# Ranges of targets at a step of 125 edges, their arithmetic behind the key tops, and a last sum on VectorE

## The chip, the cores and the metric

The kernel runs on one core of one Trainium2 chip. The metric is device time in microseconds (us): 1844.26 is the median of three runs of the kernel before (1841.1 to 1844.3). Lower is better.

## The reference

1250 nodes with 512 features go through one layer of a graph transformer. All arithmetic is in f32. Cut to what matters:

```
xn = layernorm(x)
# 1. graph attention, 4 heads of 512: 41250 edges (src, dst), sorted by dst
q, k, v = (xn @ W + b).reshape(n, 4, 512) for W in (Wq, Wk, Wv)
alpha = (q[dst] * k[src]).sum(-1) / sqrt(512)
attn  = softmax of alpha over the edges of one dst
gnn   = layernorm(x_attn @ Wlin + blin + x_attn[:, :512])
        with x_attn = sum over edges of attn * v[src]  +  xn @ Wskip + bskip
# 2. linear attention, 8 heads of 64: q, k, v = split(layernorm(xn) * gamma @ w_qkv.T)
k = softmax(k, over the nodes); q = softmax(q, over the 64 features) / 8
mix = layernorm(((k.T @ v) applied to q) @ w_out.T)
h = x + gnn + mix
# 3. mixture of 32 experts, top 2, 98 slots an expert
o   = relu(slots @ W1 + b1) @ W2 + b2            # per expert
out = h + sum over the two chosen of weight * o
```

An edge can occur more than once, so the kernel makes a matrix of counts, counts[target, source], and attends densely, with each probability times its count.

## The kernel before

The kernel is a row of stages with a barrier between them, in this order: `stage_norm` (line 290), `stage_mix` (line 1896, with a first block for keys, values and the context, and a second for the queries), `stage_count` (line 476), `stage_fold`, `stage_attend`, `stage_tail` and `stage_experts` (line 2297). Within a stage every engine has its own program, written out by hand; an engine executes its program in order and waits on semaphores that the others raise.

**Counting.** The 41250 edges are cut into 330 *steps* of 125 edges (one edge a partition), and three steps make a *block* of 375; there are 110 blocks. `stage_count` goes over 20 *windows* of 64 targets. For a window it multiplies, for each step, a one-hot matrix of the targets with one of the sources and adds them up in PSUM. The edges are sorted by target, so a window needs only a range of blocks. Work is done in *turns* of two blocks (`SETS = 2`, six steps). In each turn VectorE makes two target matrices (line 542) and five source matrices (line 544), ScalarE makes the sixth (lines 560 and 564), and TensorE runs twelve matmuls (line 602, two halves for each step). `windows` does the first turn of a window in straight code and the others in a loop `Fori(now, until, SETS)` whose bounds come from a register.

**The ranges.** Which blocks a window needs is worked out on the chip. `make_codes` (line 188) reduces each block's targets to a minimum and a maximum, `turn` (line 201) has TensorE spread these two columns of 110 over 20 partitions, `copy_codes` (line 216) copies them to SBUF, and `make_spans` (line 228) compares them with the window's bounds and gets for each of 20 windows a first block and a last. The range is then widened to an even number of blocks and at least four. It is a chain of some 20 small VectorE instructions; line 246 is one of them, a multiplication of the block numbers by a constant:

```
self.link(dve, dve.tensor_scalar(self.over[:, 0, :], self.block_no[:, :], float(SETS), None, ALU.mult))
```

`make_spans` is the first that VectorE does in the first block of `stage_mix`. Behind it come `top(0)`, `top(1)`, `turn(0)`, `top(2)`, `turn(1)`, `top(3)`, `turn(2)`, `turn(3)`. A `top(f)` (lines 1987 and 1990) takes the keys of 128 features out of PSUM, scales them, and finds their maximum over the nodes; ScalarE then takes the exponential (line 1946). A `turn(f)` (line 1997) copies the transposed exponentials from PSUM to SBUF. ScalarE's order is two exponentials, five rows of values (line 1953), two exponentials, five rows. TensorE's order is keys 0 and 1 (line 2049), values 0 to 4 (line 2072), transposition 0 (line 2057), keys 2, transposition 1, keys 3, values 5 to 9. The values have two banks in PSUM, so value 2 waits until ScalarE has taken value 0. In the same block GpSimd clears two tiles and then makes the 20 tables of target numbers, `dst_no`, with one iota each (line 185). SP issues the transfers that clear memory, and then moves the finished ranges to one partition (line 258); the block ends when these have landed.

**The end.** In `stage_experts` each expert's rows are added by an indirect, accumulating transfer (line 2379, GpSimd's queue) to one of two arrays in DRAM: `acc_rows` for the even experts, `acc_odd` for the odd ones. Expert 31 goes to `acc_rows` too, behind expert 30. When all odd experts but this one have landed, SP copies `acc_odd` to the output (line 2365). When everything has landed, GpSimd adds `acc_rows` to the output by an accumulating transfer from DRAM to DRAM (line 2385), and waits for it.

Of the kernel before, what the change touches and what calls it, by code (L numbers as in the profile page):

```python
# [20 lines left out]
P = 128  # L21
# [20 lines left out]
SETS = 2  # L42
MID = SIDES * N // 2
SHIFT = 128
# [79 lines left out]
class Edges:  # L124


    def __init__(self, b, src, dst):
        self.src, self.dst = src, dst
        self.col = b.sb("g_col", [TOK, SUB * (SHIFT + SETS)])
        self.code = b.sb("g_code", [TOK, SUB * (SHIFT + SETS)], F16)  # L130
        self.side_no = b.sb("g_side_no", [TOK, SIDE], F16)
        self.span_row = b.sb("g_span_row", [1, NW], I32)
        self.dst_no = b.sb("g_dst_no", [TOK, NW, P, SUB], F16)

    def open_spans(self, tmp):
        self.block_no = tmp.sb("g_block_no", [NW, NEB])
        self.window = tmp.sb("g_window", [NW, 2])
        self.reach_row = tmp.sb("g_reach_row", [NW, 2 * NEB])
        self.over = tmp.sb("g_over", [NW, 2, NEB])
        self.at = tmp.sb("g_at", [NW, 2, NEB])  # L140
        self.span = tmp.sb("g_span", [NW, 2])
        self.blocks = tmp.sb("g_blocks", [NW, 2])
        self.span_int = tmp.sb("g_span_int", [NW, 1], I32)

    def open(self, tmp):
        self.raw = tmp.sb("g_raw", [NEB, 2, EB], I32)
        self.row = tmp.sb("g_row", [NEB, 2, EB])
        self.upper = tmp.sb("g_upper", [NEB, EB])
        self.code_row = tmp.sb("g_code_row", [NEB, 2, EB])
        self.reach = tmp.sb("g_reach", [NEB, 2])  # L150
        self.turn_bank = [tmp.ps(f"g_turn{w}", [P, 512]) for w in range(2)]
        self.reach_bank = tmp.ps("g_reach_bank", [P, 512])
# [22 lines left out]
    def make_iotas(self, pool):  # L175
        pool.iota(self.window[:, :], [[WIN - 1, 2]], base=0, channel_multiplier=WIN,
                  allow_small_or_imprecise_dtypes=True).then_inc(self.iota_ready, 1)
        pool.iota(self.block_no[:, :], [[1, NEB]], base=0, channel_multiplier=0,
                  allow_small_or_imprecise_dtypes=True).then_inc(self.iota_ready, 1)
        pool.iota(self.side_no[:, :], [[1, SIDE]], base=0, channel_multiplier=0,  # L180
                  allow_small_or_imprecise_dtypes=True).then_inc(self.iota_ready, 1)
# [7 lines left out]
    def make_codes(self, dve):  # L189
# [3 lines left out]
        dve.tensor_reduce(self.reach[:, 0:1], self.row[:, 1, :], AX.X, ALU.min).then_inc(self.reach_ready, 1)  # L193
        dve.tensor_reduce(self.reach[:, 1:2], self.row[:, 1, :], AX.X, ALU.max).then_inc(self.reach_ready, 1)
# [33 lines left out]
    def make_spans(self, dve):  # L228
        dve.wait_ge(self.reach_copied, 1)
        dve.wait_ge(self.iota_ready, 2)  # L230

        dve.tensor_scalar(self.over[:, 0, :], self.reach_row[:, 0:NEB], self.window[:, 1:2], None, ALU.is_le)
        self.link(dve, dve.tensor_scalar(self.over[:, 1, :], self.reach_row[:, NEB:2 * NEB], self.window[:, 0:1], None,
                                         ALU.is_ge))
        self.link(dve, dve.tensor_tensor(self.over[:, 0, :], self.over[:, 0, :], self.over[:, 1, :], ALU.mult))

        dve.scalar_tensor_tensor(self.at[:, 0, :], self.block_no[:, :], -float(NEB - 2 * SETS), self.over[:, 0, :], ALU.add, ALU.mult)
        self.link(dve, dve.scalar_tensor_tensor(self.at[:, 1, :], self.block_no[:, :], 1.0, self.over[:, 0, :], ALU.add, ALU.mult))
        dve.tensor_reduce(self.span[:, 0:1], self.at[:, 0, :], AX.X, ALU.min)
        self.link(dve, dve.tensor_reduce(self.span[:, 1:2], self.at[:, 1, :], AX.X, ALU.max))  # L240
        self.link(dve, dve.tensor_scalar(self.span[:, 0:1], self.span[:, 0:1], 0.0, float(NEB - 2 * SETS), ALU.min, ALU.add))
        self.link(dve, dve.scalar_tensor_tensor(self.span[:, 1:2], self.span[:, 0:1], 2.0 * SETS, self.span[:, 1:2], ALU.add, ALU.max))

        blocks, most = self.blocks[:, 0:1], self.blocks[:, 1:2]
        self.link(dve, dve.tensor_tensor(blocks, self.span[:, 1:2], self.span[:, 0:1], ALU.subtract))
        self.link(dve, dve.tensor_scalar(self.over[:, 0, :], self.block_no[:, :], float(SETS), None, ALU.mult))
        self.link(dve, dve.tensor_scalar(self.over[:, 0, :], self.over[:, 0, :], blocks, None, ALU.is_lt))
        self.link(dve, dve.tensor_reduce(blocks, self.over[:, 0, :], AX.X, ALU.add))
        self.link(dve, dve.tensor_scalar(blocks, blocks, float(SETS), None, ALU.mult))
        self.link(dve, dve.tensor_scalar(most, blocks, -1.0, float(NEB), ALU.mult, ALU.add))  # L250
        self.link(dve, dve.tensor_tensor(self.span[:, 0:1], self.span[:, 0:1], most, ALU.min))
        self.link(dve, dve.tensor_tensor(self.span[:, 1:2], self.span[:, 0:1], blocks, ALU.add))
# [37 lines left out]
def stage_norm(nc, x, edges, ident, xnT, xrow, inputs):  # L290
# [4 lines left out]
    with ExitStack() as ctx:  # L295
# [13 lines left out]
        gamma_bank = b.ps("n_gamma_bank", [P, 512])  # L309
        x_loaded = [b.sem(f"n_x_loaded{g}") for g in range(NG)]  # L310
# [132 lines left out]
        def _(pe):  # L443
# [27 lines left out]
            turn(0, DC)  # L471
            edges.turn(pe, ident)
# [3 lines left out]
def stage_count(nc, edges, counts, fold_inputs):  # L476
# [3 lines left out]
    with ExitStack() as ctx:  # L480
# [17 lines left out]
        def span(engine, w):  # L498
            both = engine.value_load(edges.span_row[0:1, w:w + 1], min_val=2 * SETS * SHIFT, max_val=NEB * SHIFT + NEB - 2 * SETS)
            return both & (SHIFT - 1), both >> 7  # L500

        def windows(engine, start, block, end, between=lambda w: None):
# [31 lines left out]
        def _(dve):  # L534
# [4 lines left out]
            def hot(w, r, ring, opens):  # L539
                dve.wait_ge(hot_used, serial)  # L540
                codes = edges.code[:, bass.ds(r * SUB, SUB)].unsqueeze(1).to_broadcast([TOK, P, SUB])
                dve.tensor_tensor(dst_hot[:, ring, :, :], edges.dst_no[:, w, :, :], codes, ALU.is_equal)
                for k in range(SUB - 1 if ring == SETS - 1 else SUB):
                    dve.tensor_scalar(src_hot[:, ring, k, :], edges.side_no[:, :], edges.col[:, bass.ds(r * SUB + k, 1)], None,  # L544
# [6 lines left out]
        def _(act):  # L551
# [1344 lines left out]
def stage_mix(nc, xrow, xnT, edges, ident, inputs, mixed, mixed_norm, slots_in, acc_rows, acc_odd):  # L1896
# [6 lines left out]
    with ExitStack() as ctx:  # L1903
# [74 lines left out]
        def _(dve):  # L1978
# [43 lines left out]
            edges.make_spans(dve)  # L2022
# [5 lines left out]
            top(3)  # L2028
            turn(2)
# [267 lines left out]
def stage_experts(nc, join, slots_in, acc_rows, acc_odd, inputs, ident, out_rows):  # L2297

    E, RING = EXPERTS, inputs.RING
    with ExitStack() as ctx:  # L2300
# [27 lines left out]
        copied = b.sem("e_copied")  # L2328
        added = b.sem("e_added")
# [14 lines left out]


        @block.sync
        def _(sp):
# [7 lines left out]
            with sp.Fori(0, E // RING - 1) as i:  # L2355
                for k in range(RING):
# [92 lines left out]
        def _(dve):  # L2449
# [183 lines left out]
```

## Time and profile before

| what | value |
|---|---|
| median of three runs | 1844.26 us (1841.1 to 1844.3) |
| the profiled execution's own time | 1841.22 us |
| its span | 1839.5 us |
| TensorE matmul busy | 1628.3 us (89%) |
| TensorE weight load busy | 1348.1 us (73%) |
| VectorE busy | 1050.0 us (57%) |
| ScalarE busy | 591.9 us (32%) |
| GpSimd busy | 188.0 us (10%) |
| mean granted TensorE clock | 0.949 of full speed |

PE is TensorE's matmul, PEld its weight load, DVE VectorE, ACT ScalarE, POOL GpSimd, SP SyncE. A busy share is an average over all stages, and a stage can have another limit than the whole. The stages lie in the span like this: norm from 0 to 45, the first block of mix from 45 to 165, its second block up to 235, counting from 235 to 402, folding and attention up to about 1566, experts from there to the end.

### The profile page before, as it was taken

The numbers are of one execution on the slowest core, as the hardware profiler recorded it, in microseconds if no ns is written. First come the engines' busy times: TensorE is split into PE (matmuls) and PEld (weight loads), VectorE is DVE, ScalarE is ACT, GpSimd is POOL, SyncE is SP. The second block draws the span as 40 slices with busy tenths as digits, with TensorE's granted clock in tenths as the row PEclk, the third lists the DMA queues.
The fourth block names the chain that finished last, engine by engine and source line by source line (L and its number), as shares of the span: only waits on it lengthen the run. The fifth ranks groups of instructions, "written<-read, shape, count | busy, mean of one in ns | idle before, by whom it ended". The sixth has DMA issues, their size and how long they took to land. (4 is left out here: it accounts for less than half of the span.)

```text
span 1839.5 us, 26004 instructions
## 1 busy us (share of the span) xinstructions
PE 1628.3 (89%) x8978; PEld 1348.1 (73%) x8978; DVE 1050.0 (57%) x2262; ACT 591.9 (32%) x1024; POOL 188.0 (10%) x183
## 2 busy tenths in 40 slices
PE   4488979979999799999999999999999883899993
PEld 3366734448888589888889888998898773788882
DVE  7924689985553255545544554555467765455551
ACT  3022267763332022212211221122133322455551
POOL 0800000000000044410000000000100112122121
PEclk9789989989999999999999999999999986899997
DMA  5600140004442143312011210111110217799995
GB/s 155 206 1 6 45 152 22 19 18 172 171 171 92 56 131 92 95 53 89 22 42 47 70 48 31 53 49 36 40 59 27 71 60 268 245 332 331 335 320 129
DMA packets 97811, 200.40 MB, mean 109 GB/s; under 512 B 5757, under 2 KB 8573, under 8 KB 97685
## 3 DMA queue, kind: packets, MB, share of 16 engines
q1 hardware_dynamic: 75758, 150.53, 24.4%
q0 software_dynamic: 8592, 22.45, 5.2%
q10 hardware_dynamic: 13399, 26.64, 4.2%
q8 instruction: 34, 0.56, 0.1%
q14 instruction: 28, 0.23, 0.0%
HBM read 148.94 MB, written 55.77 MB: 111 GB/s over the span
## 5 line engine op out<-in xcount | busy, mean ns | idle before, releaser
L602 PE MATMUL c_acc<-c_src_hot,c_dst_hot 125*128 125x313 bf16 x852 | 145.3, 306 | 21.9 <-DVE c_src_hot L544 16.6
L1608 ACT ACTIVATE a_score<-a_score,a_shift 125x1254 f32<-125x1254 f32 x40 | 53.8, 1346 | 301.2 <-DVE a_shift L1702 301.2
L602 PEld LDWEIGHTS c_acc<-c_src_hot,c_dst_hot 125*128 125x128 bf16 x852 | 69.6, 106 | 94.7 <-DVE c_src_hot L544 68.8
L2464 DVE TENSOR_TENSOR e_down_lo<-e_weights,e_down_hi 128x512 fp32r<-128x512 f32 x128 | 79.9, 687 | 81.6 <-ACT e_down_hi L2411 81.5
L2524 PEld LDWEIGHTS e_mid_bank<-e_rows_t,e_weights 128*128 128x128 f32 x1024 | 122.1, 196 | 3.7 <-ACT e_rows_t L2394 0.2
L2524 PE MATMUL e_mid_bank<-e_rows_t,e_weights 128*128 128x98 f32 x1024 | 121.7, 279 | 0.0
L544 DVE TENSOR_SCALAR c_src_hot<-g_side_no,g_col 125x625 bf16<-125x625 f16 x355 | 116.6, 381 | 0.0
L1806 PE MATMUL a_bank_c<-xnT_hi,a_query_w_hi 128*128 (+1 forms) x320 | 94.7, 296 | 8.6 <-DVE a_query_w_lo L1668 8.6
L1806 PE MATMUL a_bank_c<-xnT_lo,a_query_w_hi 128*128 (+1 forms) x320 | 92.7, 290 | 0.0
L1806 PE MATMUL a_bank_c<-xnT_hi,a_query_w_lo 128*128 (+1 forms) x320 | 92.4, 289 | 0.0
L1847 PE MATMUL a_bank_a<-a_value_hi,a_prob_t_hi 125*125 125x512 f32 x200 | 81.1, 406 | 0.0
L1847 PE MATMUL a_bank_b<-a_value_hi,a_prob_t_hi 125*125 125x512 f32 x200 | 80.4, 402 | 0.0
L1847 PE MATMUL a_bank_b<-a_value_lo,a_prob_t_hi 125*125 125x512 f32 x200 | 79.9, 400 | 0.0
L1847 PE MATMUL a_bank_a<-a_value_lo,a_prob_t_hi 125*125 125x512 f32 x200 | 79.6, 398 | 0.0
L1847 PE MATMUL a_bank_b<-a_value_hi,a_prob_t_lo 125*125 125x512 f32 x200 | 79.4, 397 | 0.0
L1847 PE MATMUL a_bank_a<-a_value_hi,a_prob_t_lo 125*125 125x512 f32 x200 | 79.4, 397 | 0.0
L1707 DVE SCALAR_TENSOR_TENSOR a_score<-a_count,a_score 125x1254 f32<-125x1254 uint16 x40 | 59.5, 1489 | 21.8 <-ACT a_score L1608 21.8
L1806 PEld LDWEIGHTS a_bank_c<-xnT_hi,a_query_w_hi 128*128 128x128 f32 x320 | 64.4, 201 | 9.0 <-DVE a_query_w_lo L1668 9.0
L1724 DVE SCALAR_TENSOR_TENSOR a_hold<-a_bank_b,a_inv_den,a_hold 125x512 f32<-125x512 f32 x18 | 13.5, 751 | 99.4 <-PE a_bank_b L1847 99.4
L2411 ACT ACTIVATE e_down_hi<-e_weights 128x512 fp32r<-128x512 f32 x128 | 69.6, 617 | 0.0
L1696 DVE SCALAR_TENSOR_TENSOR a_score<-a_no_edge,row_shift,a_bank_a 125x1254 f32<-125x1254 bf16 x20 | 30.4, 1521 | 67.2 <-PE a_bank_a L1829 67.2
L560 ACT ACTIVATE c_apart<-g_side_no,g_col 125x625 f16<-125x625 f16 x71 | 58.3, 821 | 27.0 <-ACT c_src_hot L564 22.6
(403 smaller groups left out, 4015.7 us busy)
## 6 DMA issues: line engine op xcount, KB each, us to landing
e_weights<-in_L_ffn_W SPq DMA_DIRECT2D x64, 1024.0 KB, 14.2
a_count<-counts_dram SPq DMA_DIRECT2D x40, 305.2 KB
a_hold<-hidden_dram ACTq DMA_DIRECT2D x18, 500.0 KB
hidden_dram<-a_hold ACTq DMA_DIRECT2D x15, 500.0 KB
slots_in_dram<-m_zero_rows SPq DMA_DIRECT2D x1, 6296.5 KB
e_rows<-slots_in_dram SPq DMA_DIRECT2D x32, 196.8 KB
f_query_raw<-in_L_gnn_Wq SPq DMA_DIRECT2D x4, 1024.0 KB
f_key_raw<-in_L_gnn_Wk SPq DMA_DIRECT2D x4, 1024.0 KB, 7.4
```

The costliest lines, as they stand in the source:

```text
L544: dve.tensor_scalar(src_hot[:, ring, k, :], edges.side_no[:, :], edges.col[:, bass.ds(r * SUB + k, 1)], None, ALU.is_equal).then_inc(hot_r ...
L560: act.activation(apart[:, :], edges.side_no[:, :], ACT.Abs, bias=edges.col[:, bass.ds(r * SUB + (SUB - 1), 1)], scale=-1.0).then_inc(apart ...
L602: ins = pe.matmul(acc[w % 2][:, i, 0:cols.stop - cols.start], dst_hot[:, ring, :, k], src_hot[:, ring, k, cols], start=opens and k == 0, s ...
L1608: act.activation(score[t][:, :], score[t][:, :], ACT.Exp, bias=shift[:, t:t + 1], scale=SCALE).then_inc(exp_done, 1)
L1696: dve.scalar_tensor_tensor(score[t][:, :].rearrange("p (b n) -> p b n", b=NB), no_edge[:, :].rearrange("p (b n) -> p b n", b=NB), row_shif ...
L1707: dve.scalar_tensor_tensor(score[t][:, :], count[t][:, :], 1.0, score[t][:, :], ALU.mult, ALU.mult, accum_out=den[:, t:t + 1]).then_inc(we ...
L1724: dve.scalar_tensor_tensor(held[:, t, :], bank[0:TOK, 0, :], inv_den[:, t:t + 1], held[:, t, :], ALU.mult, ALU.add).then_inc(added, 1)
L1806: ins = pe.matmul(half(bank_c, m), query_w[x][:, c, P * m:P * (m + 1)], xnT[y][:, c, bass.ds(g * GRP, GRP)], start=(c == 0 and n == 0), st ...
L1847: ins = pe.matmul(pair[t][0:TOK, 0, :], prob_t[x][:, s, TOK * t:TOK * (t + 1)], value[y][:, s, :], start=(s == 0 and n == 0), stop=(s == N ...
L2411: act.activation(down_t[k % 2][0][:, c, :], down[k][:, c, :], ACT.Copy).then_inc(down_hi, 1)
L2464: ins = dve.tensor_tensor(down_t[k % 2][1][:, c, :], down[k][:, c, :], down_t[k % 2][0][:, c, :].bitcast(F32), ALU.subtract)
L2524: ins = pe.matmul(mid_bank[k % 2][:, CAP * h:CAP * (h + 1)], up[k][:, c, P * h:P * (h + 1)], rows_t[k % 2][:, c, :], start=(c == 0), stop= ...
```

## The change

- **Ranges in steps.** Minimum and maximum are taken for each of the 330 steps instead of each of the 110 blocks, and a range begins and ends at a step. It is still widened to whole turns of six steps (`TURN`), at least two. To spread six columns of 110 instead of two, TensorE does six small matmuls, into two banks; VectorE copies them with two instructions instead of one. The tiles of `make_spans` are 330 wide instead of 110.
- **`make_spans` moves** from ahead of `top(0)` to behind `top(3)`.
- **The last sum.** Expert 31 goes to `acc_odd`. The copy on SP and the accumulating transfer on GpSimd go. In their place SP loads both arrays into SBUF, in three pieces (2048, 2048 and 904 columns of 128 partitions) into tiles that held expert weights; the even pieces when expert 30 has landed, the odd ones when expert 31 has. VectorE adds each pair, and SP stores each sum.

```
+TURN = SETS * SUB
-SHIFT = 128
+SHIFT_BITS = 9
+SHIFT = 1 << SHIFT_BITS
...
-        dve.tensor_reduce(self.reach[:, 0:1], self.row[:, 1, :], AX.X, ALU.min).then_inc(self.reach_ready, 1)
-        dve.tensor_reduce(self.reach[:, 1:2], self.row[:, 1, :], AX.X, ALU.max).then_inc(self.reach_ready, 1)
+        targets = self.row[:, 1, :].rearrange("r (k e) -> r k e", k=SUB)
+        dve.tensor_reduce(self.reach[:, 0, :], targets, AX.X, ALU.min).then_inc(self.reach_ready, 1)
+        dve.tensor_reduce(self.reach[:, 1, :], targets, AX.X, ALU.max).then_inc(self.reach_ready, 1)
...
         for w in range(2):
-            ins = pe.matmul(self.reach_bank[0:NW, NEB * w:NEB * (w + 1)],
-                            self.reach[:, w:w + 1].to_broadcast([NEB, NW]), ident[0:NEB, 0:NEB],
-                            start=True, stop=True)
+            for k in range(SUB):
+                ins = pe.matmul(self.reach_banks[w][0:NW, NEB * k:NEB * (k + 1)],
+                                self.reach[:, w, k:k + 1].to_broadcast([NEB, NW]), ident[0:NEB, 0:NEB],
+                                start=True, stop=True)
...
-        dve.tensor_copy(self.reach_row[:, :], self.reach_bank[0:NW, 0:2 * NEB]).then_inc(self.reach_copied, 1)
+        for w in range(2):
+            dve.tensor_copy(self.reach_row[:, w, :].rearrange("q (r k) -> q r k", k=SUB),
+                            self.reach_banks[w][0:NW, 0:STEPS].rearrange("q (k r) -> q r k", k=SUB)).then_inc(self.reach_copied, 1)
...
-        self.link(dve, dve.tensor_scalar(self.over[:, 0, :], self.block_no[:, :], float(SETS), None, ALU.mult))
+        self.link(dve, dve.tensor_scalar(self.over[:, 0, :], self.step_no[:, :], float(TURN), None, ALU.mult))
...
                 for ring in range(SETS):
-                    block(w, first + ring, ring, ring == 0)
-                now, until = first + SETS, stop
+                    block(w, first + SUB * ring, ring, ring == 0)
+                now, until = first + TURN, stop
...
-                with engine.Fori(now, until, SETS) as r:
+                with engine.Fori(now, until, TURN) as r:
                     for ring in range(SETS):
-                        block(w, r + ring, ring, False)
+                        block(w, r + SUB * ring, ring, False)
...
-                codes = edges.code[:, bass.ds(r * SUB, SUB)].unsqueeze(1).to_broadcast([TOK, P, SUB])
+                codes = edges.code[:, bass.ds(r, SUB)].unsqueeze(1).to_broadcast([TOK, P, SUB])
...
+            pe.wait_ge(gamma_ready, 1)
             edges.turn(pe, ident)
...
-            edges.make_spans(dve)
             top(0)
             top(1)
             turn(0)
             top(2)
             turn(1)
             top(3)
+            edges.make_spans(dve)
             turn(2)
             turn(3)
...
-            sp.wait_ge(scattered[1], 16 * (E // 2 - 1))
-            sp.dma_start(out_rows.rearrange("n c -> (n c)").rearrange("(q m) -> q m", q=16),
-                         acc_odd[0:N, :].rearrange("n c -> (n c)").rearrange("(q m) -> q m", q=16)).then_inc(copied, 16)
+            sp.wait_ge(mid_done, E)
+            sp.wait_ge(scattered[0], 16 * (E // 2))
+            for c, (cols, even, odd) in enumerate(pieces):
+                sp.dma_start(even, flat(acc_rows)[:, cols]).then_inc(even_loaded[c], 16)
+            sp.wait_ge(down_ready, E)
+            sp.wait_ge(scattered[1], 16 * (E // 2))
+            for c, (cols, even, odd) in enumerate(pieces):
+                sp.dma_start(odd, flat(acc_odd)[:, cols]).then_inc(odd_loaded[c], 16)
+            for c, (cols, even, odd) in enumerate(pieces):
+                sp.wait_ge(summed, c + 1)
+                sp.dma_start(flat(out_rows)[:, cols], even).then_inc(stored[c], 16)
+            for c in range(len(pieces)):
+                sp.wait_ge(stored[c], 16)
...
-                if e == E - 1:
-                    pool.wait_ge(scattered[0], 16 * (E // 2))
                 pool.indirect_dma_start(
-                    out=(acc_rows if e == E - 1 else (acc_rows, acc_odd)[e % 2])[:, :],
+                    out=(acc_rows, acc_odd)[e % 2][:, :],
...
-            pool.wait_ge(copied, 16)
-            pool.wait_ge(scattered[1], 16 * (E // 2))
-            pool.dma_start(out_rows.rearrange("n c -> (n c)").rearrange("(q m) -> q m", m=2000),
-                           acc_rows[0:N, :].rearrange("n c -> (n c)").rearrange("(q m) -> q m", m=2000),
-                           accum_op=ALU.add, max_dma_last_dim=8000).then_inc(added, 16)
-            pool.wait_ge(added, 16)
...
+            for c, (cols, even, odd) in enumerate(pieces):
+                dve.wait_ge(even_loaded[c], 16)
+                dve.wait_ge(odd_loaded[c], 16)
+                dve.tensor_tensor(even, even, odd, ALU.add).then_inc(summed, 1)
```

## Rows read from the trace of the kernel before

**Rows 1.** Stretches: length, busy of PE, PEld, DVE, ACT, POOL; clock, DMA share, GB/s

```profile
100.00:200.00 100.00, 88.18 (x460) 72.50 (x459) 41.74 (x71) 23.74 (x43) 0.00 (x0) 0.98 0.03 10
...
900.00:1000.00 100.00, 100.00 (x571) 91.24 (x570) 51.40 (x80) 20.05 (x30) 0.00 (x0) 1.00 0.13 44
```

**Rows 2.** The same view, 75 to 85 us

```profile
75.00:85.00 10.00, 0.00 (x0) 0.00 (x0) 10.00 (x1) 0.00 (x0) 10.00 (x6) 0.50 0.39 133
```

**Rows 3.** Timeline of VectorE: start, duration, instruction, [idle before and releaser]

```profile
46.98 0.25 DVE L240 TENSOR_REDUCE g_span<-g_at 20x1 f32<-20x110 f32 x1
...
47.80 37.74 DVE L246 TENSOR_SCALAR g_over<-g_block_no 20x110 f32<-20x110 f32 x1
...
86.88 0.15 DVE L253 SCALAR_TENSOR_TENSOR g_span_int<-g_span 20x1 int32<-20x1 f32 x1
...
89.87 1.51 DVE L1987 TENSOR_TENSOR m_key_exp<-m_key_bank,m_scale_row 128x1000 f32<-128x1000 f32 x2
```

**Rows 4.** Timeline of GpSimd, the last 14 of its 20 iotas

```profile
58.96 26.51 POOL L185 IOTA g_dst_no<- 125x384 f16 x14
```

**Rows 5.** Timeline of TensorE, ScalarE and VectorE in the first block of mix

```profile
59.20 0.39 PE L2072 MATMUL m_row_bank<-m_wt_v_hi,xnT_hi 128*125 128x512 f32 x1
...
94.24 1.24 ACT L1953 ACTIVATE xrow<-m_row_bank,m_scale 125x512 f32<-125x512 f32 x2
...
94.96 0.79 PE L2072 MATMUL m_row_bank<-m_wt_v_hi,xnT_hi 128*125 128x512 f32 x1 [30.02 <-ACT xrow L1953]
...
106.61 1.55 DVE L1997 COPY m_shared<-m_key_bank 125x1024 f32<-125x1024 f32 x2 [13.74 <-PE m_key_bank L2057]
108.22 0.84 PE L2049 MATMUL m_key_bank<-xnT_hi,m_wt_k_hi 128*128 128x500 f32 x3 [1.65 <-DVE m_shared L1997]
...
119.92 1.41 PE L2049 MATMUL m_key_bank<-xnT_hi,m_wt_k_hi 128*128 128x500 f32 x3 [3.48 <-DVE m_shared L1997]
```

**Rows 6.** Timelines of GpSimd and VectorE where both work, in attention

```profile
656.98 1.29 POOL L1551 TENSOR_TENSOR a_base_row<-a_base_row,a_vec 125x512 f32<-125x512 f32 x1
...
657.48 0.69 DVE L1786 TENSOR_TENSOR a_value_sum<-a_bank_a,value_bias 125x512 f32<-125x512 f32 x1 [0.25 <-PE a_bank_a L1879]
658.87 1.32 DVE L1790 TENSOR_TENSOR a_value_lo<-a_value_sum,a_value_hi 125x512 fp32r<-125x512 f32 x1 [0.70 <-ACT a_value_hi L1648]
```

**Rows 7.** Timeline of the norm stage around the copies of the ranges

```profile
18.81 0.92 PE L205 MATMUL g_reach_bank<-ident,g_reach 110*20 110x110 f32 x4
...
24.60 0.37 DVE L218 COPY g_reach_row<-g_reach_bank 20x220 f32<-20x220 f32 x1
...
24.89 0.48 DVE L224 COPY g_col<-g_turn 125x330 f32<-125x330 f32 x1
...
31.43 3.31 PE L458 MATMUL n_bank<-ident,xrow 125*128 125x125 f32 x16 [8.65 <-DVE m_wt_k_lo L393]
```

**Rows 8.** Counting: one group of instructions by line, then two starts of blocks

```profile
L544 DVE TENSOR_SCALAR c_src_hot<-g_side_no,g_col 125x625 bf16<-125x625 f16 x355 | 116.6, 381 | 0.0
...
305.74 0.42 DVE L542 TENSOR_TENSOR c_dst_hot<-g_dst_no,g_code 125x384 bf16<-125x384 f16 x1
...
307.88 0.42 DVE L542 TENSOR_TENSOR c_dst_hot<-g_dst_no,g_code 125x384 bf16<-125x384 f16 x1
```

**Rows 9.** The end: chain of waits, us to landing of transfers, stretch 1809 to 1813

```profile
1806.56 8.91 DMA acc_dram<-e_out,e_tags
...
1816.28 4.48 DMA acc_dram<-e_out,e_tags
...
1821.33 1.03 POOL out L2385
...
out<-acc_odd_dram SPq DMA_DIRECT2D x1, 2500.0 KB, 10.2
out<-acc_dram POOLq DMA_DIRECT2D x1, 2500.0 KB, 15.0
...
1809.00:1813.00 4.00, 0.00 (x0) 0.00 (x0) 0.00 (x0) 0.64 (x1) 0.00 (x0) 0.96 0.96 321
```

More of the change, by code:

```diff
@@ L128, in __init__ @@
         self.src, self.dst = src, dst
[L129 to L130 removed]
+        self.col = b.sb("g_col", [TOK, SHIFT + 2 * TURN])
+        self.code = b.sb("g_code", [TOK, SHIFT + 2 * TURN], F16)
         self.side_no = b.sb("g_side_no", [TOK, SIDE], F16)
@@ L135, in open_spans @@
     def open_spans(self, tmp):
-        self.block_no = tmp.sb("g_block_no", [NW, NEB])
+        self.step_no = tmp.sb("g_step_no", [NW, STEPS])
         self.window = tmp.sb("g_window", [NW, 2])
-        self.reach_row = tmp.sb("g_reach_row", [NW, 2 * NEB])
-        self.over = tmp.sb("g_over", [NW, 2, NEB])
-        self.at = tmp.sb("g_at", [NW, 2, NEB])
+        self.reach_row = tmp.sb("g_reach_row", [NW, 2, STEPS])
+        self.over = tmp.sb("g_over", [NW, 2, STEPS])
+        self.at = tmp.sb("g_at", [NW, 2, STEPS])
         self.span = tmp.sb("g_span", [NW, 2])
-        self.blocks = tmp.sb("g_blocks", [NW, 2])
+        self.steps = tmp.sb("g_steps", [NW, 2])
         self.span_int = tmp.sb("g_span_int", [NW, 1], I32)
@@ L177, in make_iotas @@
                   allow_small_or_imprecise_dtypes=True).then_inc(self.iota_ready, 1)
-        pool.iota(self.block_no[:, :], [[1, NEB]], base=0, channel_multiplier=0,
+        pool.iota(self.step_no[:, :], [[1, STEPS]], base=0, channel_multiplier=0,
                   allow_small_or_imprecise_dtypes=True).then_inc(self.iota_ready, 1)
@@ L234, in make_spans @@
+        self.link(dve, dve.tensor_scalar(self.over[:, 1, :], self.reach_row[:, 1, :], self.window[:, 0:1], None,
                                          ALU.is_ge))
         self.link(dve, dve.tensor_tensor(self.over[:, 0, :], self.over[:, 0, :], self.over[:, 1, :], ALU.mult))
-        dve.scalar_tensor_tensor(self.at[:, 0, :], self.block_no[:, :], -float(NEB - 2 * SETS), self.over[:, 0, :], ALU.add, ALU.mult)
-        self.link(dve, dve.scalar_tensor_tensor(self.at[:, 1, :], self.block_no[:, :], 1.0, self.over[:, 0, :], ALU.add, ALU.mult))
+        dve.scalar_tensor_tensor(self.at[:, 0, :], self.step_no[:, :], -float(STEPS - 2 * TURN), self.over[:, 0, :], ALU.add, ALU.mult)
@@ L239, in make_spans @@
+        self.link(dve, dve.scalar_tensor_tensor(self.at[:, 1, :], self.step_no[:, :], 1.0, self.over[:, 0, :], ALU.add, ALU.mult))
         dve.tensor_reduce(self.span[:, 0:1], self.at[:, 0, :], AX.X, ALU.min)
         self.link(dve, dve.tensor_reduce(self.span[:, 1:2], self.at[:, 1, :], AX.X, ALU.max))
-        self.link(dve, dve.tensor_scalar(self.span[:, 0:1], self.span[:, 0:1], 0.0, float(NEB - 2 * SETS), ALU.min, ALU.add))
-        self.link(dve, dve.scalar_tensor_tensor(self.span[:, 1:2], self.span[:, 0:1], 2.0 * SETS, self.span[:, 1:2], ALU.add, ALU.max))
@@ L250, in make_spans @@
-        self.link(dve, dve.tensor_scalar(most, blocks, -1.0, float(NEB), ALU.mult, ALU.add))
+        self.link(dve, dve.tensor_scalar(self.span[:, 0:1], self.span[:, 0:1], 0.0, float(STEPS - 2 * TURN), ALU.min, ALU.add))
+        self.link(dve, dve.scalar_tensor_tensor(self.span[:, 1:2], self.span[:, 0:1], 2.0 * TURN, self.span[:, 1:2], ALU.add, ALU.max))
+        steps, most = self.steps[:, 0:1], self.steps[:, 1:2]
+        self.link(dve, dve.tensor_tensor(steps, self.span[:, 1:2], self.span[:, 0:1], ALU.subtract))
@@ L251, in make_spans @@
+        self.link(dve, dve.tensor_scalar(self.over[:, 0, :], self.step_no[:, :], float(TURN), None, ALU.mult))
+        self.link(dve, dve.tensor_scalar(self.over[:, 0, :], self.over[:, 0, :], steps, None, ALU.is_lt))
+        self.link(dve, dve.tensor_reduce(steps, self.over[:, 0, :], AX.X, ALU.add))
+        self.link(dve, dve.tensor_scalar(steps, steps, float(TURN), None, ALU.mult))
+        self.link(dve, dve.tensor_scalar(most, steps, -1.0, float(STEPS), ALU.mult, ALU.add))
         self.link(dve, dve.tensor_tensor(self.span[:, 0:1], self.span[:, 0:1], most, ALU.min))
-        self.link(dve, dve.tensor_tensor(self.span[:, 1:2], self.span[:, 0:1], blocks, ALU.add))
+        self.link(dve, dve.tensor_tensor(self.span[:, 1:2], self.span[:, 0:1], steps, ALU.add))
@@ L498, in span @@
         def span(engine, w):
-            both = engine.value_load(edges.span_row[0:1, w:w + 1], min_val=2 * SETS * SHIFT, max_val=NEB * SHIFT + NEB - 2 * SETS)
-            return both & (SHIFT - 1), both >> 7
+            both = engine.value_load(edges.span_row[0:1, w:w + 1], min_val=2 * TURN * SHIFT,
+                                     max_val=STEPS * SHIFT + STEPS - 2 * TURN)
+            return both & (SHIFT - 1), both >> SHIFT_BITS
         def windows(engine, start, block, end, between=lambda w: None):
@@ L2327, in stage_experts @@
         scattered = [b.sem(f"e_scattered{i}") for i in range(2)]
-        copied = b.sem("e_copied")
-        added = b.sem("e_added")
+        even_loaded = [b.sem(f"e_even_loaded{c}") for c in range(3)]
+        odd_loaded = [b.sem(f"e_odd_loaded{c}") for c in range(3)]
+        stored = [b.sem(f"e_stored{c}") for c in range(3)]
+        summed = b.sem("e_summed")
         turned = b.sem("e_turned")
@@ L2340, in stage_experts, with flat @@
         block = ctx.enter_context(nc.Block())
+        def flat(dram):
+            return dram[0:N, :].rearrange("n c -> (n c)").rearrange("(p m) -> p m", p=P)
+        PIECE = DC * D
+        pieces = []
+        for c in range(3):
+            cols = slice(PIECE * c, min(PIECE * (c + 1), N * D // P))
+            pieces.append((cols, *(w[c][:, :, :].rearrange("p c n -> p (c n)")[:, 0:cols.stop - cols.start] for w in (up, down))))
         @block.sync
```

19 lines of the change are left out of this document (7 added, 12 removed).

## The prediction

> **What bounds the kernel now.** I read first the stretches of 100 us, to see which engine fills each stage. Where attention runs, TensorE is busy all the time at full clock, 100.00 of 100 us at 1.00 [rows 1]; nothing of the change lies there, and that part is only moved. The change touches four places ahead of it and behind it, and each has a limit of its own.
>
> The largest shows when the stretches are cut finer. From 75 to 85 us TensorE and ScalarE do nothing, while VectorE and GpSimd are both busy throughout [rows 2]. The timeline of VectorE says with what: one instruction, line 246, 20x110 numbers times a constant, takes 37.74 us from 47.80, so it ends at 85.54 [rows 3]. The timeline of GpSimd gives the reason: its 20 iotas for `dst_no` run without a gap, and the last ends at 58.96 + 26.51 = 85.47 [rows 4]. So VectorE's instruction stood until GpSimd let it go. What queues behind it is `top(0)`, and through it everything: no maximum, so no exponential on ScalarE, so ScalarE does not come to its first row of values (94.24), so TensorE, which has done values 0 and 1, waits 30.02 us for a free bank [rows 5]. That wait is on the path that sets the end, since TensorE runs on from there nearly without a gap.
>
> In counting, VectorE is the limit. A turn of two blocks takes it 307.88 - 305.74 = 2.14 us, with one instruction directly behind the other [rows 8]. At the end, the last two scatters land one after the other, at 1806.56 + 8.91 = 1815.47 and 1816.28 + 4.48 = 1820.76, and the accumulating transfer issued at 1821.33 lands 15.0 us later, at 1836.3 [rows 9]; the span ends at 1839.5.
>
> **The change part by part.** The sum is made against the profiled execution's own 1841.2 us, which is 3.0 below the median of the runs and level with the lowest.
>
> *The move of `make_spans`.* With it gone from the head, VectorE does `top(0)` when keys 0 are done and `top(1)` when keys 1 are, about 59.3 (values 0 start at 59.20 [rows 5]). Before, from the end of the ranges (87.03) to ScalarE's first row (94.24) two tops and two exponentials took 7.2 us, and a top is 2.84 of it (87.03 to 89.87) [rows 3, 5]. So from keys 1 to the first row it is 7.2 - 2.84 = 4.4 us: the row starts at 63.7, takes half of 1.24, and is done at 64.3. TensorE is through values 1 at 94.96 - 30.02 = 64.94 [rows 5]. It need not wait, and the 30.0 us go whole. What is late next is TensorE's own work.
>
> A little more goes with them. In the idle stretch the granted clock is 0.50, the level of 1.2 GHz [rows 2], and the first matmul behind it took 0.79 us against 0.39 for the same one at 59.20 [rows 5]. Between 94.96 and the copy at 106.61 lie 11.65 us; three values at (64.94 - 59.20)/2 = 2.87 are 8.6, and the other 3.05 are a transposition and the slow start. I take 2.0 for the slow start, with 0 and 3 as ends. The move is worth 32.0 us.
>
> *Is VectorE stopped again?* The iotas still run until 85.47, and now other instructions of VectorE fall beside them: two tops and the copy of `turn(0)`, which comes at 106.61 - 32.0 = 74.6. The tops are a product with one operand from PSUM, and a maximum. A reduction ran beside the iotas in 0.25 us (line 240) [rows 3], and a product with an operand from PSUM beside a GpSimd product in 0.69 (line 1786), while the next, with both operands in SBUF, was held and took 1.32 (line 1790) [rows 6]. So the tops run free. For a copy out of PSUM beside GpSimd there is no row. Its ends are 0, if it behaves as line 1786, the nearest instruction that reads PSUM, and 85.47 - 74.6 = 10.9 us, if it is held as line 246 was. I take 0.
>
> The Trainium skill speaks against this step: its page "SBUF — State Buffer", section "Who interferes with whom", counts copies among the instructions that can take the port pair that VectorE shares with GpSimd, and says that the second to issue then stops until the first is through. Its page "VectorE: DVE Perf Modes", section "Mode 2×_2P", limits that mode to operands in SBUF, because PSUM has one read port. By the first alone the sum would be 10.9 us higher, by both together it stays; line 246, SBUF to SBUF and held for 37.74 us, agrees with both.
>
> `make_spans` itself now stands behind `top(3)`. Keys 3 start at 119.92 - 32 = 88 and need some 8 us, a top 2.84, so it starts near 99, 13 us after the last iota: line 246 finds GpSimd idle. Without that line the chain from 46.98 to 87.03 is 40.05 - 37.74 = 2.3 us [rows 3], by estimate some 4 with the six instructions ahead of it; ten of them get 330 columns for 110, at 0.11 us for 110 columns (0.48 for 330 against 0.37 for 220 [rows 7]), 2.2 us more. These 6 us lie under TensorE's values 5 to 9, 5 x 2.87 = 14 us, ahead of transposition 2, whose copy is the next that VectorE has to do. Cost 0; with the cover gone, 6. SP's one transfer of the ranges starts near 105 instead of 87. Nothing of SP's queues behind it but the waits that end the block, and that block's end moves only from 165 to 133.
>
> *Shorter ranges.* 355 source matrices on VectorE, five a turn, are 71 turns [rows 8]. I worked the ranges out from the sorted targets of the reference's inputs: with limits at blocks 12 windows need four turns, 7 three and the last two, 71 as in the trace; with limits at steps 4 windows need four, 15 three and the last two, 63. Eight turns less at 2.14 us are 17.1 us. The ends: 8 x 2.3 = 18.4, if each turn carries its share of the whole stage (163 us over 71), and 8 x 5 x 116.6/355 = 13.1, the source matrices alone [rows 8], if another engine's gaps fill the rest. The loop only loses a multiplication of its register by three.
>
> *Six columns for two in the norm stage.* TensorE has eight more passes at 0.92/4 = 0.23 us, 1.8 us, ahead of an idle time of 8.65 us in which it waits for VectorE, so 0 (1.8 without that cover). VectorE's copies are that wait: two of 330 columns at 0.48 for one at 0.37, 0.6 us more on the path [rows 7]. The minimum and maximum read as many elements as before. GpSimd's wider iota runs at the start, long before it is needed.
>
> *The last sum.* Without SP's copy beside it, expert 30's scatter should need what the undisturbed one needed, 4.48 for 8.91, and land at 1811.0; expert 31's no longer waits for it. From there 2500 KB are loaded twice and stored once, 7.68 MB. At the 321 GB/s of the last busy stretch [rows 9] that is 23.9 us, until 1835.0, and the last add (904 columns, 1.1 us by 0.69 for 512 [rows 6]) comes on top: 1836.1 against 1836.3. So 0. The ends: at the copy's 2.56 MB in 10.2 us, 251 GB/s, it is 30.6 us, or +7; with the even loads wholly hidden it is 16 us, or -7. I hold to the row of 321, since both arrays go between DRAM and SBUF in long rows.
>
> Sum: 1841.2 - 32.0 - 17.1 + 0.6 + 0 = 1792.7, so **1793 us**.
>
> **The rivals.**
> 1. *The copy is held until 85.47.* 10.9 us of the move are lost: 1804. For it: the iotas run on for those 10.9 us. Against it: line 1786.
> 2. *The stall is only handed on.* Already `top(0)` is held until 85.47. Of the move remain the 1.5 us from 85.54 to 87.03: 1841.2 - 1.5 - 17.1 + 0.6 = 1823. Against it: lines 240 and 1786.
> 3. *The change does not do what it says in counting.* TensorE or ScalarE needs the time that VectorE gives up, or the ranges come out as long as before: 1810. Against it: VectorE has no gap in a turn.
> 4. *Slower: the pause was what kept the clock up.* Without it TensorE is held at the 1.2 GHz level from the first values on, through the rest of mix. It was busy 88.18 of the 100 us from 100 to 200 [rows 1]; twice that is 88 us more: 1880. It decides from 48 us of such loss, a little over half of that stretch. Against it: attention, 100 us long without a pause at 1.00 [rows 1].
>
> **How the numbers follow.** The forecast has 87%, rival 1 5%, rival 2 3%, rival 3 3%, rival 4 2%. The forecast's own ends are a tail of -7 to +7, a clock of -1 to +2 and counting of -1 to +4, hardly all at once: 1785 to 1801. Up to 1804 the range takes in rival 1. A change of 0.2%, 3.7 us, is about what a measurement of this kernel can tell from none. Rivals 1 to 3 are all faster than that, so faster 97%, within 1%, slower 2%.
>
> **What would show it.** Line 246 takes under 1 us, and no instruction of VectorE beside the iotas is longer than before. TensorE's idle time of 30.02 us ahead of line 2072 is gone. The copy of `turn(0)` starts near 75 and takes 1.55. Line 544 has 315 instructions, and a turn still takes 2.14. The last store lands within a few us of where the accumulating transfer did, counted from the last matmul. The prediction is wrong if the copy or a top takes over 10 us, if line 544 still counts over 340, or if the tail grows by over 10.

## The result, and the profile after

The changed kernel takes **1790.16 us** (median of four runs, 1787.62 to 1791.42), against 1844.28 us for the kernel before (1841.10 to 1850.37): a ratio of 0.9701, 95% interval 0.9674 to 0.9728, 54.1 us less. The profiled execution took 1791.42 us, of which 1789.7 are its span.

The stretch from 75 to 85 us, in which TensorE did nothing [rows 2], now reads (length, busy of PE, PEld, DVE, ACT and POOL, clock, DMA share, GB/s):

```profile
75.00:85.00 10.00, 8.22 (x46) 7.09 (x46) 2.78 (x4) 0.00 (x0) 10.00 (x6) 1.00 0.43 147
```

GpSimd is as busy as before, VectorE was not held, and the granted clock is 1.00 instead of 0.50. The timeline of GpSimd, and then that of VectorE, show what lies beside what:

```profile
47.34 38.51 POOL L187 IOTA g_dst_no<- 125x384 f16 x20
```

```profile
59.90 1.52 DVE L1995 TENSOR_TENSOR m_key_exp<-m_key_bank,m_scale_row 128x1000 f32<-128x1000 f32 x2 [3.85 <-PE m_key_bank L2057]
61.45 1.46 DVE L1998 TENSOR_REDUCE m_key_top<-m_key_exp 128x1 f32<-128x1250 f32 x1
74.89 1.56 DVE L2005 COPY m_shared<-m_key_bank 125x1024 f32<-125x1024 f32 x2 [11.98 <-PE m_key_bank L2065]
...
104.54 0.32 DVE L251 TENSOR_SCALAR g_over<-g_step_no 20x330 f32<-20x330 f32 x1
```

The iotas run until 47.34 + 38.51 = 85.85. In that time the tops and the copies out of PSUM keep their lengths (the copies took 1.55 before [rows 5]), and the old line 246, now 251, finds GpSimd idle: 0.32 us for three times the columns, against 37.74 [rows 3].

TensorE's timeline has the start of the keys, then keys 3, and the first query of mix's second block. First that query before, then the changed kernel:

```profile
164.94 0.47 PE L2240 MATMUL m_query_bank<-m_wt_q_hi,xnT_hi 128*125 128x512 f32 x1 [1.83 <-PEq L1903]
```

```profile
45.89 0.81 PE L2057 MATMUL m_key_bank<-xnT_hi,m_wt_k_hi 128*128 128x500 f32 x3 [0.76 <-PEq L300]
...
88.19 1.41 PE L2057 MATMUL m_key_bank<-xnT_hi,m_wt_k_hi 128*128 128x500 f32 x3 [3.47 <-DVE m_shared L2005]
89.40 1.25 PE L2057 MATMUL m_key_bank<-xnT_lo,m_wt_k_hi 128*128 128x500 f32 x3
...
94.36 0.72 PE L2057 MATMUL m_key_bank<-xnT_hi,m_wt_k_hi 128*128 128x500 f32 x3
...
137.26 0.47 PE L2248 MATMUL m_query_bank<-m_wt_q_hi,xnT_hi 128*125 128x512 f32 x1 [1.83 <-PEq L1911]
```

So the first query is 27.7 us earlier, although the copy at 74.89 was already 31.7 us earlier than in [rows 5]. The rest went to the clock: behind its pause of 3.47 us TensorE needs 1.25 us for three matmuls that take 0.72 from 94.36 on, and the context matmuls take 12.1 us instead of 9.2, at a granted clock of 0.75. Their group, then their stretch:

```profile
L2108 PE MATMUL m_row_bank<-m_shared,xrow 125*128 125x128 f32 x80 | 12.1, 327 | 0.8 <-DVE m_wt_v_lo L2015 0.8
```

```profile
118.70:130.80 12.10, 12.09 (x81) 12.09 (x82) 2.14 (x9) 1.31 (x7) 0.00 (x0) 0.75 0.00 1
```

This is not the change's doing. A second profile of the same kernel, taken later, has the same group at 9.2 us and a clock of 1.00, keys 3 at full speed sooner, and the first query at 132.72, 32.2 us earlier than before:

```profile
L2108 PE MATMUL m_row_bank<-m_shared,xrow 125*128 125x128 f32 x80 | 9.2, 276 | 0.8 <-DVE m_wt_v_lo L2015 0.8
```

```profile
117.00:126.30 9.30, 9.26 (x81) 9.23 (x82) 2.17 (x9) 1.32 (x7) 0.00 (x0) 1.00 0.01 2
```

```profile
132.72 0.76 PE L2248 MATMUL m_query_bank<-m_wt_q_hi,xnT_hi 128*125 128x512 f32 x1 [1.83 <-PEq L1911]
```

Not all of the 32.2 us lasts: in this profile the first queries (132.7 to 141.0) run at 0.83 of the clock, before the change they ran at 1.00. Counting starts 30.9 us earlier than before in this profile, 26.2 in the first.

In counting, the source matrices of VectorE (line, count, then busy us and mean ns) answer to [rows 8]:

```profile
L552 DVE TENSOR_SCALAR c_src_hot<-g_side_no,g_col 125x625 bf16<-125x625 f16 x315 | 103.3, 380 | 0.0
```

315 are 63 turns. Of the end, the chain of waits, then stretches:

```profile
1765.96 6.28 DMA acc_odd_dram<-e_out,e_tags
...
1772.68 9.08 DMA e_weights<-acc_odd_dram
```

```profile
1772.70:1776.70 4.00, 0.00 (x0) 0.00 (x0) 0.00 (x0) 0.00 (x0) 0.00 (x0) 0.50 1.00 419
...
1788.90:1789.70 0.80, 0.00 (x0) 0.00 (x0) 0.00 (x0) 0.00 (x0) 0.00 (x0) 0.50 0.00 0
```

In this stretch the loads go at 419 GB/s, and the span ends 0.85 us behind the last byte (1788.84). In the kernel before, the last byte was through at 1835.98, and 3.5 us of nothing followed, of which this stretch is a part:

```profile
1836.10:1838.60 2.50, 0.00 (x0) 0.00 (x0) 0.00 (x0) 0.00 (x0) 0.00 (x0) 0.50 0.00 0
```

From the last matmul to the end it was 30.6 us and is 24.7; in the second profile 27.3. There expert 31's scatter took 7.90 us instead of 6.28 and the loads behind it 9.96 instead of 9.08, and a stretch of the loads went at 369 GB/s:

```profile
1770.60:1774.60 4.00, 0.00 (x0) 0.00 (x0) 0.00 (x0) 0.00 (x0) 0.00 (x0) 0.50 0.98 369
```

In that profile the even loads were given out 1.13 us behind the start of that scatter, in the first 1.33. Another profile with 1.13 (the filler, below) has a scatter of 7.83 us. Whether the early loads make the scatter longer is not tested.

### The profile page after: what moved, and what is told of

Read it like the earlier page. It is cut to its first block and busy times, and to the rows that moved or that the text cites. A ratio compares the mean times of both kernels' runs of the same rounds, so it can differ in the third digit from the quotient of the medians.

```text
span 1789.7 us, 25597 instructions
## 1 busy us (share of the span) xinstructions
PE 1613.0 (90%) x8890; PEld 1341.6 (75%) x8890; DVE 1003.2 (56%) x2210; ACT 579.8 (32%) x1008; POOL 186.7 (10%) x182
## 5 line engine op out<-in xcount | busy, mean ns | idle before, releaser
L610 PE MATMUL c_acc<-c_src_hot,c_dst_hot 125*128 125x313 bf16 x756 | 128.6, 307 | 21.9 <-DVE c_src_hot L552 16.1
L610 PEld LDWEIGHTS c_acc<-c_src_hot,c_dst_hot 125*128 125x128 bf16 x756 | 62.4, 106 | 85.2 <-DVE c_src_hot L552 59.3
L552 DVE TENSOR_SCALAR c_src_hot<-g_side_no,g_col 125x625 bf16<-125x625 f16 x315 | 103.3, 380 | 0.0
L873 DVE TENSOR_TENSOR f_turn_lo<-f_turn_bank,f_turn_hi 128x512 fp32r<-128x512 f32 x64 | 42.8, 689 | 42.4 <-ACT f_turn_hi L790 39.2
```

The source lines that it names most:

```text
L610: ins = pe.matmul(acc[w % 2][:, i, 0:cols.stop - cols.start], dst_hot[:, ring, :, k], src_hot[:, ring, k, cols], start=opens and k == 0, s ...
L873: dve.tensor_tensor(part[1][:, j, :], turn_bank[u % 2][:, :], part[0][:, j, :].bitcast(F32), ALU.subtract).then_inc(turn_ready, 1)
```

## The experiments

Each was timed against the kernel before on the same chip. The first four shared runs of it with a median of 1843.56 us, the next four one of 1843.50, the last two one of 1842.04.

**Each part alone.** *Only the move:*

```
-            edges.make_spans(dve)
             top(0)
...
             top(3)
+            edges.make_spans(dve)
```

> Only the move: make_spans stands behind top(3); ranges of blocks of 375 and the old tail stay. Theory (the two lines were held some 37 us by GpSimd's iotas, and the stall went straight to PE): mixing ends 27 to 28 us earlier, as in the changed kernel, and nothing else moves: about 1816. Rival (the held lines were hidden, and the whole gain is of counting and the tail): within 2 us of 1844. Rival (a shorter stall costs clock elsewhere): 1820 to 1830.

1811.50 us, ratio 0.9828 (0.9812 to 0.9845): 32.1 us less (28.6 to 34.7). That is more than I expected after the first profile, and what the prediction had. TensorE's timeline:

```profile
87.28 1.16 PE L2049 MATMUL m_key_bank<-xnT_hi,m_wt_k_hi 128*128 128x500 f32 x3 [3.48 <-DVE m_shared L1997]
...
132.42 0.76 PE L2240 MATMUL m_query_bank<-m_wt_q_hi,xnT_hi 128*125 128x512 f32 x1 [1.83 <-PEq L1903]
```

The first query is 32.5 us earlier than before, and 32.1 counted from the start of the keys, which came 0.4 earlier. Here the context matmuls kept their 9.2 us.

*Only the form of the held lines*, which stay at the head of the queue:

```
-        self.link(dve, dve.tensor_scalar(self.over[:, 0, :], self.block_no[:, :], float(SETS), None, ALU.mult))
-        self.link(dve, dve.tensor_scalar(self.over[:, 0, :], self.over[:, 0, :], blocks, None, ALU.is_lt))
+        self.link(dve, dve.tensor_tensor(self.over[:, 0, :], self.block_no[:, :], self.block_no[:, :], ALU.add))
+        self.link(dve, dve.scalar_tensor_tensor(self.over[:, 0, :], self.over[:, 0, :], blocks, self.over[:, 0, :], ALU.is_lt, ALU.bypass))
```

> Only the form of the two held lines: doubling as block_no + block_no by tensor_tensor, the comparison by scalar_tensor_tensor; both stand at the head of the queue as before, beside GpSimd's iotas. Theory (it is the tensor_scalar form from SBUF to SBUF that can't go on beside GpSimd's iotas): each takes about 0.3 us, the stall of some 37 us is gone, 1816 to 1820. Rival (any VectorE instruction on SBUF operands is held there, so that only the place in the queue helps): one of them still takes some 37 us and the time stays within 2 us of 1844.

1812.96 us, 0.9836 (0.9819 to 0.9852), 30.6 less and 3 below what I expected. GpSimd and VectorE:

```profile
48.08 38.51 POOL L185 IOTA g_dst_no<- 125x384 f16 x20
```

```profile
49.38 0.26 DVE L246 TENSOR_TENSOR g_over<-g_block_no 20x110 f32<-20x110 f32 x1
49.68 0.32 DVE L247 SCALAR_TENSOR_TENSOR g_over<-g_over,g_blocks 20x110 f32<-20x110 f32 x1
50.03 0.26 DVE L248 TENSOR_REDUCE g_blocks<-g_over 20x1 f32<-20x110 f32 x1
50.32 0.14 DVE L249 TENSOR_SCALAR g_blocks<-g_blocks 20x1 f32<-20x1 f32 x1
```

All of them run beside the iotas. So the stall does not hang on the place in the queue alone: two other forms for two lines are worth as much as the move, within the intervals. Even the one with the same form but one column (line 249) is not held. The form shows in this kernel once more, ahead of the iotas: beside GpSimd's memsets the first two lines of `make_spans` (232 and 233), each a `tensor_scalar` of 110 columns from SBUF, took 0.93 and 0.80 us, against 0.26 each in the kernel with only the move, where GpSimd is idle by then. The Trainium skill, page "SBUF — State Buffer", section "Who interferes with whom", says of an instruction with two inputs from SBUF that it is in the way of GpSimd's reads, not of a GpSimd instruction that only writes. An iota reads no tile, and line 246 as an addition of two SBUF inputs went through in 0.26 us: the trace agrees.

*Only the finer ranges* (`make_spans` again at the head, the old end):

> Only the finer ranges: make_spans back at the head of the queue (held as before) and the old tail. Theory (counting costs 2.14 us for each turn of the loop, 63 in place of 71): counting 16 to 17 us shorter, norm 0.5 longer, so about 1828, with the doubling still held about 37 us. Rival (PE or ScalarE sets the pace of the loop, and fewer comparisons are lost in waits): 1844.

1827.63 us, 0.9921 (0.9904 to 0.9937): 15.9 less (11.6 to 17.7). VectorE, TensorE, and the group of source matrices:

```profile
46.60 39.27 DVE L238 TENSOR_SCALAR g_over<-g_reach_row,g_window 20x330 f32<-20x330 f32 x1
```

```profile
98.92 0.79 PE L2080 MATMUL m_row_bank<-m_wt_v_hi,xnT_hi 128*125 128x512 f32 x1 [33.85 <-ACT xrow L1961]
```

```profile
L552 DVE TENSOR_SCALAR c_src_hot<-g_side_no,g_col 125x625 bf16<-125x625 f16 x315 | 103.3, 379 | 0.0
```

I had the wrong line: not the doubling is held but the second comparison, the one that the iotas (from 47.19) met on the way. Everything wide behind it then comes after the iotas, so TensorE waits 33.85 us, 3.8 more than in [rows 5]. The stage of counting, from its first matmul to its last, took 144.8 us instead of 161.6: 16.8 less. With the 3.8 us of longer waiting the profile accounts for 13.0 of the 15.9, and the rest lies within the interval.

*Only the new end:*

> Only the tail: both halves of the experts' results read back, added by VectorE and stored, in place of GpSimd's accumulating transfer; the rest is the kernel before. Theory (7.68 MB go at some 420 GB/s in place of 321, and the ending behind the last landing is some 2.4 us shorter): 5.9 us less, 1838.4. Rival of the prediction (same bytes, same rate, no gain): 1843 to 1845. Between them, 1841: only one of the two parts is real.

1838.57 us, 0.9972 (0.9959 to 0.9984): 5.0 less, between 2.9 and 7.6. From the last matmul to the end it was 24.9 us. The chain of waits shows the same transfers as in the changed kernel:

```profile
1813.26 6.43 DMA acc_odd_dram<-e_out,e_tags
...
1820.11 9.11 DMA e_weights<-acc_odd_dram
```

This kernel's mix is that of the kernel before, and still its first query came 3.5 us later:

```profile
168.44 0.47 PE L2240 MATMUL m_query_bank<-m_wt_q_hi,xnT_hi 128*125 128x512 f32 x1 [1.83 <-PEq L1903]
```

Its context matmuls took 12.1 us, at a granted clock of 0.75. That is the clock's loss of the first profile, in a kernel without the move.

**The end taken apart.** *Shorter rows:* the transfers are split into pieces of 512 columns.

```
-    sp.dma_start(even, flat(acc_rows)[:, cols]).then_inc(even_loaded[c], 16)
+    for a in parts(cols):      # 512 columns each
+        sp.dma_start(even[:, a], flat(acc_rows)[:, cols][:, a]).then_inc(even_loaded[c], 16)
...                            # and so for the odd loads and the stores
```

> The changed kernel with each transfer of the tail's loads and stores split into transfers of 512 columns, so that the contiguous stretch is 2 KB in place of 8 KB. Theory (the length of the stretch makes the 421 GB/s): the tail falls to some 335 GB/s and is 4 us longer, 1794. Rival (the rate is that of transfers between DRAM and SBUF, whatever the stretch): within 1 us of the changed kernel.

1787.97 us, and 1789.35 for the changed kernel beside it. The stretch of the loads:

```profile
1772.70:1776.70 4.00, 0.00 (x0) 0.00 (x0) 0.00 (x0) 0.00 (x0) 0.00 (x0) 0.50 1.06 394
```

394 GB/s, where the two profiles of the changed kernel have 419 and 369 with the long rows: no effect of the row's length shows beyond their spread, neither in the rate nor in the time. The rate did not fall to 335, and the time did not grow by 4 us.

*Stores on GpSimd's queue:*

```
-sp.dma_start(flat(out_rows)[:, cols], even).then_inc(stored[c], 16)
...
+pool.dma_start(flat(out_rows)[:, cols], even).then_inc(stored[c], 16)
...              # the waits for `summed` and `stored` move with them
```

> The changed kernel with the three stores of the sums (and the wait for them) given out by GpSimd's queue in place of SP's. Theory (the kernel's end stands 3.5 us behind the last byte of a transfer of GpSimd's queue and 0.85 behind one of SP's): the end comes about 3.5 us behind the last byte again, the time is 2.7 us longer than the changed kernel, about 1792, and if GpSimd also gives its transfers out more slowly, up to 1795. Rival (the 3.5 us belong to the accumulating kind of transfer, not to the queue): the ending stays near 0.85 us and the time at 1789 to 1790.

1791.75 us, 0.9719 (0.9693 to 0.9746). That is 2.4 more than the 1789.35 of the changed kernel below, which was timed on another chip (ratio 0.9711), too little to rest on times alone; the stretches of the end show it directly:

```profile
1786.20:1787.40 1.20, 0.00 (x0) 0.00 (x0) 0.00 (x0) 0.00 (x0) 0.00 (x0) 0.50 0.85 344
1787.80:1790.30 2.50, 0.00 (x0) 0.00 (x0) 0.00 (x0) 0.00 (x0) 0.00 (x0) 0.50 0.00 0
```

The last byte is through at 1787.40, and the span ends at 1791.2: 3.8 us of nothing, with plain stores. So it is not the accumulating kind of transfer that makes the long ending, but that the kernel ends on GpSimd. The edit moves the stores and the wait for them together, so the queue and the engine that waits are not told apart. In the middle of a kernel the same queue is quick: before the change the last scatter's bytes were through by 1820.45, and its wait was over at 1820.76 [rows 9]. The other kernels agree: 3.5 us in each of the four profiles that end on GpSimd's accumulating transfer, 0.84 to 1.02 in each of the seven that end on SP's.

**The pauses ahead of keys 2 and 3.** They were there before the change [rows 5]. The changed kernel once more:

> The changed kernel once more, as the baseline of the three that follow: 1788 to 1791 by every theory.

1789.35 us, 0.9711 (0.9690 to 0.9733). *Twelve matmuls that nobody reads, between transposition 1 and keys 3:*

```
             turn(1)
+            bank_free(5)
+            for c in range(DC):
+                for n, (x, y) in enumerate(PARTS):
+                    pe.matmul(row_bank[1][0:TOK, :], xnT[x][:, c, TOK * 5:TOK * 6], wt[2][y][:, c, :], ...)
             keys(3)
```

> The changed kernel with 12 matmuls whose results nobody reads between turn(1) and keys 3, where PE stood still for 3.47 us. Theory (the pause lets the clock fall): the first group of keys 3 takes about 0.85 us in place of 1.41, the first value starts some 1 us earlier, 1 to 4 us less. Rival (the clock is low there anyway, for what went before): the groups of keys 3 stay at 1.25 to 1.41, and the time within 0.5 us of the changed kernel or later by what the filler overruns.

```profile
86.75 0.83 PE L2057 MATMUL m_key_bank<-xnT_hi,m_wt_k_hi 128*128 128x500 f32 x3 [0.69 <-DVE m_shared L2005]
87.41 0.73 PE L2057 MATMUL m_key_bank<-xnT_lo,m_wt_k_hi 128*128 128x500 f32 x3
```

```profile
86.00:96.00 10.00, 9.31 (x47) 7.89 (x47) 2.77 (x5) 0.69 (x2) 0.00 (x0) 1.00 0.01 2
```

With TensorE busy ahead of them, keys 3 run at full speed from the start, at a granted clock of 1.00 (the changed kernel's stretch is shown below, 0.83). The first query came at 130.31, 2.4 us earlier than in the profile beside it. But the keys had started 0.9 us earlier too (44.45, 45.34), so 1.5 are the filler's. The time does not show it: 1789.30 us (1786.65 to 1791.45), against an expected 1 to 4 us less. Attention and the experts took it back in this profile, as they differ by some us from one profile to the next.

*Useful work in the pauses:* values 0 to 3 ahead of transposition 0, value 4 ahead of keys 2, values 5 and 6 ahead of keys 3, and ScalarE's rows to match.

```
-            for t in range(5):
+            for t in range(4):
                 values(t)
             turn(0)
+            values(4)
             keys(2)
             turn(1)
+            values(5)
+            values(6)
             keys(3)
-            for t in range(5, NT):
+            for t in range(7, NT):
```

> The changed kernel with other orders in the mix: values 0 to 3 before turn(0), value 4 before keys 2, values 5 and 6 before keys 3, and ScalarE's evictions to match. Theory (PE's pauses ahead of keys 2 and 3, 1.4 and 3.47 us, cost their length, and the clock that falls behind them costs some 1 to 4 us more): the pauses are filled, 4 to 8 us less than the changed kernel, 1782 to 1786. Rival (the pauses come back at another place, since the keys' tops then end later and the queries wait for them): within 1 us of the changed kernel. Rival (the clock is low in the mix whatever PE does): only the pauses, 3 to 5 us less.

1779.77 us, 0.9656 (0.9636 to 0.9675). The stretch of keys 3 in this kernel, and then in the changed kernel beside it:

```profile
86.00:96.00 10.00, 10.00 (x52) 8.43 (x51) 1.47 (x2) 0.76 (x2) 0.00 (x0) 1.00 0.00 0
```

```profile
86.00:96.00 10.00, 8.43 (x36) 7.15 (x37) 1.52 (x3) 1.43 (x2) 0.00 (x0) 0.83 0.01 2
```

The first query comes at 125.38, 7.3 us earlier than 132.72: the pauses' 1.65 + 3.48, the 1.7 that keys 3 took longer at the lower clock (8.70 against 7.02), and 0.5, of which 0.15 are an earlier start of the keys and the rest no row explains.

> The version with values between the keys once more, in more rounds: 1779 to 1782, 8 to 10 us less than the changed kernel. If the first reading was luck of the clock: 1784 to 1786, as much as the pauses and the slow groups of keys 3 account for.

1781.05 us, 0.9659 (0.9634 to 0.9685). So this version beats both kernels, by 8 to 10 us against the changed one, more than the 4 to 8 that I first expected. The 7.3 us are shown; the other 1 to 2 lie within the spread of the runs.

## Why the prediction was right

1792.7 us were predicted, 1790.16 and 1789.35 measured. The time is met more closely than the change, and that is luck: the sum starts from 1841.2, 3.0 below the median. As a change it says -48.5 us, and -54.1 were measured. Of the 5.6 that are missing, 5.0 are the last sum. By its steps:

- **The move, -32.0.** Right: -32.1 alone (-28.6 to -34.7). The 30.0 us of waiting are gone. From the start of the keys (0.5 us later) to the copy it is 32.2 us less, so the slow start was 2.2, not 2.0. The lines for rivals 1 and 2, a held copy or top, show 1.56 and 1.52 us. Rival 4, a lower clock through the rest of mix, did not come: from the start of the keys to the first query the two profiles of the changed kernel differ by 4.0 us, and a kernel without the move lost 3.7. So the forecast's own end of +2 for the clock was too narrow for a single profile. From the start of the keys to the first matmul of counting, the six profiles without the stall and with this order of the mix need 160.0 to 165.5 us, the two with the stall and ranges of blocks 192.2 and 197.4.
- **The mechanism.** GpSimd's iotas stop VectorE, but not every instruction: from SBUF to SBUF a `tensor_scalar` of 110 or 330 columns is held; a sum, a `scalar_tensor_tensor` and a reduction of 110 columns are not. The copy out of PSUM, for which the prediction had no row, took 1.56 us beside the iotas. Which line it hits depends on what VectorE has reached when the iotas begin. The prediction spoke of line 246 alone.
- **`make_spans` under the values, 0, and 6 without that cover.** Right: it runs from 100.90 to 106.69, 5.8 us, with the next copy at 112.97. Without the cover, at the head, the finer ranges cost 3.8.
- **Shorter ranges, -17.1.** Nearly: 63 turns as worked out, and counting is 16.7 to 17.1 us shorter in three profiles. Rival 3 falls. The 2.14 us of [rows 8] were one of the shorter turns: the stage over its turns is 161.6/71 = 2.28 us before and 144.9/63 = 2.30 after.
- **Six columns for two, +0.6.** On VectorE it is so: from the first copy of the ranges to the normalisation of `xrow` it is 2.64 us (25.02 to 27.66) instead of 2.12 (24.60 to 26.72), +0.5. The end of the stage can't show it: the keys start between 44.45 and 46.15 in the eight profiles with this norm stage, and between 44.98 and 46.50 in the four with the old one.
- **The last sum, 0.** This term failed, within its ends of -7 to +7: it is worth -5.0 (-2.9 to -7.6). Two things were mis-sized. The rate of 321 GB/s came from a stretch in which SP's copy from DRAM to DRAM was running. From the first load to the last byte it was 380 in the first profile of the changed kernel, and 335 in the second. From the last matmul to the last byte four profiles with the old end took 27.1 to 27.7 us, six with the new end and long rows on SP's queue 23.9 to 26.5, on the mean 2.4 less. And the sum ran to the last landing on both sides, as if what follows were equal: the span ends 3.5 us behind the last byte on GpSimd's queue and 0.85 behind that on SP's, 2.65 less.

Added up, -32.1 and -5.0 from times and -16.8 and +0.5 from profiles make -53.4; -54.1 and -54.2 were measured.

What stays open is why the clock falls at the context matmuls in one profile and not in the next. The profiles hold one coincidence: in the three of twelve with 12.1 us (the changed kernel's first, the new end alone, the shorter rows) six groups of keys 3 had run at the lower clock, in the other nine at most four. No run shows which leads to which.

## What to carry to other kernels

When one instruction of an engine takes a hundred times its usual time, look at which other engine stops working at the moment it ends; then ask whether another form of the same instruction runs beside that work, since it may cost less than a new order. A small gap that lies behind a big one stays in the profile when the big one goes: fill it with work that is there anyway, and count the slower matmuls behind it too. Of a kernel's end, look at the time behind the last byte, and which engine gives out and awaits the last transfer.

## What the hardware showed beside

- The span went on for 3.5 to 3.8 us behind the last byte when the kernel's last transfer was GpSimd's, and for 0.84 to 1.02 us when it was SP's.
- A `tensor_scalar` on a single column ran beside the iotas in 0.14 us; with 110 or 330 columns it was held until they ended.
- Loads from DRAM to SBUF in rows of 8 KB a partition went at 419 GB/s in one profile and at 369 in another of the same kernel, and in rows of 2 KB at 394. An accumulating transfer from DRAM to DRAM showed 206 to 213.
- A run of 20 iotas without a gap held one VectorE instruction until the last had ended (37.74 and 39.27 us).
